# Two graph layers on 4096 nodes: first neighbours of 22 tiles gathered between the layers, the second layer's list rearranged

**Profile.** How to read it: one execution, slowest core, us unless ns; L and a number is a source line. 1 busy time by engine, 2 the same in 40 slices (tenths; PEclk the granted TensorE clock), 3 DMA queues, 4 the chain that set the end, 5 groups by cost and what they waited for, 6 DMA issues and landing times.

```text
span 687.7 us, 9719 instructions
## 1 busy us (share of the span) xinstructions
PE 465.5 (68%) x2568; PEld 387.5 (56%) x2568; DVE 421.2 (61%) x2177; ACT 291.8 (42%) x583; POOL 353.5 (51%) x347
## 2 busy tenths in 40 slices
PE   2387887877768678777767777663745746765635
PEld 1265665766657567575656677542634535554524
DVE  8744467995776668756776566541734646464624
ACT  2867566564555646575564444400211122121202
POOL 5003346775655556555655550176573747667550
PEclk9988998998988898888998788755876869688779
DMA  9968767677676776767631311133341423334231
GB/s 274 414 221 318 280 236 285 217 281 280 206 269 204 261 259 225 286 219 288 214 140 51 106 49 62 69 107 85 92 118 58 123 84 113 103 100 122 86 98 50
DMA packets 39086, 121.28 MB, mean 176 GB/s; under 512 B 7700, under 2 KB 25566, under 8 KB 34932
## 3 DMA queue, kind: packets, MB, share of 16 engines
q1 hardware_dynamic: 18772, 80.62, 31.8%
q0 software_dynamic: 16080, 35.80, 18.2%
q10 hardware_dynamic: 4176, 4.19, 1.8%
HBM read 116.13 MB, written 12.58 MB: 187 GB/s over the span
## 4 chain that ended last, share of the span: by engine, by line
PE 33%; issue 19%; DVE 16%; another core or an unknown queue 14%; ACT 12%; POOL 2%; DMA 2%; DVEq 0%; ACTq 0%; POOLq 0%; SPq 0%
PE z L1077 9%; ACT junk L833 5%; PE o L1087 4%; PE code L1020 4%; PE lists L1153 2%; PE g_rows L1153 2%; PE by_row L1010 2%; ACT G L880 2%; PE by_row L1169 1%; PE code L1038 1%; PE o L1010 1%; PE o L1169 1%; DVE prod L478 1%; POOL HJ L341 1%
## 5 line engine op out<-in xcount | busy, mean ns | idle before, releaser
L332 POOL DMA_INDIRECT HJ<-h_rows,NBR x192 | 200.6, 1045 | 198.6 <-DVE NBR L465 147.7
L341 POOL DMA_INDIRECT HJ<-h_rows,NBR x96 | 94.8, 987 | 63.9 <-DMA h_rows<-G 35.0
L833 ACT ACTIVATE junk<-A 128x2048 bf16<-128x2048 f32 x64 | 121.7, 1901 | 0.2
L1077 PEld LDWEIGHTS z<-DG,HJ 128*128 128x128 f32 x768 | 113.8, 232 | 3.8
L1077 PE MATMUL z<-DG,HJ 128*128 128x128 f32 x768 | 111.5, 313 | 0.0
L347 POOL DMA_INDIRECT HJ<-h_rows,A x47 | 48.6, 1035 | 49.8 <-DVE A L668 35.8
L1020 PE MATMUL code<-A,POW 128*128 128x256 bf16 x512 | 70.6, 292 | 2.1 <-issue 2.1
L874 ACT COPY ZT<-z 128x256 f32<-128x256 f32 x32 | 11.9, 371 | 135.1 <-remote 74.9
L478 DVE CUSTOM_DVE_ANT_0 prod<-G,HJ 128x256 f32<-128x256 f32 x160 | 64.0, 418 | 0.0
L1038 PE MATMUL code<-LST,A 128*128 128x42 f32 x216 | 35.9, 321 | 38.2 <-DVE A L653 34.8
L1038 PEld LDWEIGHTS code<-LST,A 128*128 128x128 f32 x216 | 33.2, 229 | 48.9 <-DVE A L653 42.2
(11 more groups left out here) (188 smaller groups left out, 981.2 us busy)
## 6 DMA issues: line engine op xcount, KB each, us to landing
A<-in_adj_dram SPq DMA_DIRECT2D x32, 2048.0 KB
HJ<-h_rows,NBR POOLq DMA_INDIRECT x288
X<-in_x_dram SPq DMA_DIRECT2D x4, 1024.0 KB, 10.8
h_rows<-G SPq DMA_DIRECT2D x4, 1024.0 KB, 8.7
out_dram<-junk SPq DMA_DIRECT2D x32, 128.0 KB
h_rows<-G ACTq DMA_DIRECT2D x3, 1024.0 KB
h_rows<-G ACTq DMA_DIRECT2D x1, 768.0 KB
HJ<-h_rows,A POOLq DMA_INDIRECT x47
```

The lines of the kernel that those rows point to most:

```text
L332: g.indirect_dma_start(out=HJ[:, t % SLOTS, c, :], out_offset=None, in_=table0, in_offset=bass.IndirectOffsetOnAxis(ap=NBR[:, t, c:c + 1], ...
L341: g.indirect_dma_start(out=HJF[:, t % DRING * K2 + k, :], out_offset=None, in_=table1, in_offset=bass.IndirectOffsetOnAxis(ap=NBR[:, t, k: ...
L833: checked.by(S_.activation(junk[:], A[:, t % ABUF, j * (N // 2):(j + 1) * (N // 2)], ACT.Square, accum_out=SQ[:, t, j:j + 1]))
L1077: mm = MM(bZ[:, d * P:(d + 1) * P], HJ[:, t % SLOTS, c, d * P:(d + 1) * P], DG[:, t % 2, c, :], start=c == 0, stop=c == CH - 1)
```

**Old kernel.**

| | before |
|---|---|
| time, median of 3 runs | 692.32 us (687.82 to 697.45) |
| the profiled execution's own time | 689.44 us |
| its span in the trace | 687.7 us |
| mean granted clock of TensorE | 0.823 |
| busy: PE, DVE, ACT, POOL | 465.5, 421.2, 291.8, 353.5 us |
| first layer's last gather starts | 408.3 us |
| second layer's first gather starts | 444.33 us |
| POOL's idle time before chunk gathers that VectorE's line 668 ended | 35.8 us, 9 times |
| second layer's gathers | 96 direct, 47 of chunks |

**Computes.**

```python
def L0(x, adj, weight, bias, node_w, edge_w):
    node_att = softmax(x @ node_w, axis=0)
    h = x @ edge_w
    e = where(adj > 0, h @ h.T, -9e15)
    return adj * (node_att * softmax(e, axis=1)) @ (x @ weight) + bias

def L1(H_in, A, W):
    A_ = A + eye(4096)
    d = rsqrt(A_.sum(axis=1))
    return relu((A_ * d[:, None] * d[None, :]) @ H_in @ W)

h = maximum(layernorm(x), 0);  x = x + L0(h, adj, ...)
h = maximum(layernorm(x), 0);  x = x + L1(h, adj, W1)
```

**Modification.** The neighbour list is turned round, so that the lowest block of columns comes first. For tiles 0 to 21 the first neighbour is gathered into a buffer of its own (`EA`) as soon as tiles 0 to 21 of the second table are stored, and only where its number is below 2816 (22 tiles); a factor `E0` takes the buffer as zero elsewhere, and such an edge becomes a twentieth entry of the stream's list. The second layer then issues two direct gathers for each of tiles 0 to 21 and three for each of the others. The stream's step goes from 184 to 188 edges a tile, which makes 48 chunks instead of 47. The groups in which the second table is made and stored are cut otherwise. `W` becomes a ring of 8 tiles, which makes room. Left out below: renamings of `W` in `decode`, and waits whose step numbers moved.

```diff
--- before.py
+++ after.py
@@ -39,9 +39,9 @@
 L = TOP + 4 + 2
 LO = L - KD
 K2 = 3
-L2 = L - K2
-LC = L2 + 1 + L
-STEP2 = 184
+L2 = L - K2 + 1
+LC = L2 + 1 + L + 1
+STEP2 = 188
 SLACK2 = 128
 LOW2 = [STEP2 * t // P for t in range(T)]
 HIGH2 = [(STEP2 * (t + 1) + SLACK2 - 1) // P for t in range(T)]
@@ -62,7 +62,10 @@
 ABUF = 3
 ADIAG = 3
 GRP = 8
-GROUPS = [(0, 8), (8, 16), (16, 24), (24, 30), (30, 32)]
+GROUPS = [(0, 8), (8, 15), (15, 22), (22, 30), (30, 32)]
+SOON = 22
+FREE = GROUPS[2][1] * P
+BASE = (135 + NBLK - 1) * BLK
 GW = D + 1
 EARLY = 12
 PER_I = 7
@@ -110,7 +113,7 @@
         AH = A[:].bitcast(BF16).rearrange("p b (n two) -> p b n two", two=2)[:, :, :, 1]
         HJ = sb("HJ", [P, SLOTS, CH, D])
 
-        W = sb("W", [P, T, TOP + 8])
+        W = sb("W", [P, LB, TOP + 8])
         VAL = sb("VAL", [P, T, L])
         PEN = sb("PEN", [P, T, L])
         DEG = sb("DEG", [P, T])
@@ -190,7 +193,7 @@
 
         bC = [bank("code0"), bank("code1")]
         bL, bG, bB, bW, bZ, bO = (bank(n) for n in ("lists", "g_rows", "by_row", "at_edges", "z", "o"))
-        PL = bL[:, 0:LC - L2 + LO]
+        PL = bL[:, 0:LO + 1 + L]
         BR = bB[:, 0:LO]
         WT = bW[:, 0:LO]
         PFX = bL[:, 256:256 + BATCH]
@@ -222,9 +225,11 @@
         MAT2 = af(W2 * L2).rearrange("p (c k) -> p c k", c=W2)
         TL2 = af(W2 * L2).rearrange("p (c k) -> p c k", c=W2)
         js2, ROWL = af(W2), af(W2)
+        E0 = af(T)
+        EA = af(SOON * D).rearrange("p (s d) -> p s d", s=SOON)
         YA = af(2 * D).rearrange("p (b d) -> p b d", b=2)
         HJF = HJ[:].rearrange("p s c d -> p (s c) d")
-        assert DRING * K2 + CRING <= SLOTS * CH
+        assert DRING * (K2 - 1) + CRING <= SLOTS * CH
         PL2 = [b[:, 0:W2 * LC].rearrange("p (c k) -> p c k", c=W2) for b in bC]
         PFX2, TOT2 = bC[0][:, 256:256 + T], bC[0][:, 320:320 + T]
 
@@ -255,14 +260,16 @@
         zt_ps, zt_sb, o_ps, x1, stat1, aggr1 = (sig(n) for n in ("z_product", "z_kept", "o_product", "x1", "stats1", "means1"))
         ve1, sq1, inv1, rd1, nm1 = (sig(n) for n in ("var1", "root1", "inverse1", "scale1", "negmean1"))
         h1 = sig("h1")
-        p_dve = Signal(sem("stream_placed"), 13)
+        p_dve = Signal(sem("stream_placed"), 18)
         p_ps = sem("stream_prefix")
         lst2 = sig("chunk_list_steps", 4)
         dist2, rmat2, listed2, acc2, rowl2, rt2 = (sig(n) for n in ("distance2", "rows_matrix2", "listed2", "chunks_listed", "rows_local", "edge_matrix2"))
-        own2, sum2a, row2, negc2 = (sig(n) for n in ("own_added", "direct_sum_a", "rows_listed2", "centres2"))
+        halves2 = sig("halves_added", 2)
+        row2, negc2 = sig("rows_listed2"), sig("centres2")
         gd = [sem(f"direct_gathered{i}") for i in range(DRING)]
         gc = [sem(f"chunk_gathered{i}") for i in range(CRING)]
-        stored1 = sem("table1_stored")
+        stored1 = [sem("table1_stored_first"), sem("table1_stored_last")]
+        gsoon = sem("soon_gathered")
         end_d, end_p = sem("flag_dve"), sem("flag_turned")
         ysum, yd, turned1, y_ps, y_sb, o1_ps, o1_sb, o_add = (sig(n) for n in ("direct_summed", "y_summed", "y_turned", "y_product", "y_kept", "o1_product", "o1_kept", "o1_added"))
         stored = [sem(f"out_stored{i}") for i in range(2)]
@@ -332,19 +339,28 @@
                     g.indirect_dma_start(out=HJ[:, t % SLOTS, c, :], out_offset=None, in_=table0,
                                          in_offset=bass.IndirectOffsetOnAxis(ap=NBR[:, t, c:c + 1], axis=0),
                                          bounds_check=N - 1, oob_is_err=False).then_inc(gath[t % SLOTS], 16)
-            g.wait_ge(stored1, 16 * len(GROUPS))
+            code.wait(g, T - 1)
+            checked.wait(g, T - 1)
+            g.wait_ge(stored1[0], 16 * 3)
+            for t in range(SOON):
+                g.indirect_dma_start(out=EA[:, t, :], out_offset=None, in_=table1[0:FREE, :],
+                                     in_offset=bass.IndirectOffsetOnAxis(ap=NBR[:, t, 0:1], axis=0),
+                                     bounds_check=FREE - 1, oob_is_err=False).then_inc(gsoon, 16)
+            g.wait_ge(stored1[1], 16 * (len(GROUPS) - 3))
             zt_ps.wait(g, T - 1)
             for t in range(T):
                 if t >= DRING:
                     ysum.wait(g, t - DRING)
-                for k in range(K2):
-                    g.indirect_dma_start(out=HJF[:, t % DRING * K2 + k, :], out_offset=None, in_=table1,
+                if t >= SOON:
+                    ysum.wait(g, t - SOON)
+                for k in range(t < SOON, K2):
+                    g.indirect_dma_start(out=HJF[:, t % DRING * (K2 - 1) + k - 1, :] if k else EA[:, t % SOON, :], out_offset=None, in_=table1,
                                          in_offset=bass.IndirectOffsetOnAxis(ap=NBR[:, t, k:k + 1], axis=0)).then_inc(gd[t % DRING], 16)
                 for c in range(HIGH2[t - 1] + 1 if t else 0, HIGH2[t] + 1):
                     acc2.wait(g, max(u for u in range(T) if LOW2[u] <= c))
                     if c >= CRING:
                         y_ps.wait(g, max(u for u in range(T) if LOW2[u] <= c - CRING))
-                    g.indirect_dma_start(out=HJF[:, DRING * K2 + c % CRING, :], out_offset=None, in_=table1,
+                    g.indirect_dma_start(out=HJF[:, DRING * (K2 - 1) + c % CRING, :], out_offset=None, in_=table1,
                                          in_offset=bass.IndirectOffsetOnAxis(ap=NBR2[:, c:c + 1], axis=0)).then_inc(gc[c % CRING], 16)
 
         @block.vector
@@ -384,43 +400,46 @@
 
             def top(t):
                 code.wait(v, t)
-                top8.by(V.max(W[:, t, 0:8], bC[t % 2][:, 0:BLK]))
+                if t % BATCH == 0 and t >= LB:
+                    dec.wait(v, t // BATCH - LB // BATCH)
+                top8.by(V.max(W[:, t % LB, 0:8], bC[t % 2][:, 0:BLK]))
 
...
-                dec.by(V.scalar_tensor_tensor(LST[:, ts, L2 + 1:], EI[:], -float(135 * BLK + N), WN[:], ALU.add, ALU.add))
+                dec.by(V.scalar_tensor_tensor(LST[:, ts, L2 + 1:L2 + 1 + L], EI[:], -1.0, WN[:], ALU.mult, ALU.add))
...
@@ -431,7 +450,7 @@
                 count.wait(v, b)
                 half.by(V.tensor_scalar(HALF[:, ts], CUM[:, ls, LO - 1], 0.5, -0.5, ALU.mult, ALU.add))
                 step(12 + BATCH)
-                nbrd.by(V.tensor_scalar(NBR[:, ts, 0:KD], DV[:], float(N), float(N), ALU.add, ALU.min))
+                nbrd.by(V.tensor_scalar(NBR[:, ts, 0:KD], DV[:], float(BASE), float(N), ALU.add, ALU.min))
 
             def positions(b):
 
@@ -462,7 +481,7 @@
 
             def last_neighbour(t):
                 jr.wait(v, t)
-                nbr.by(V.tensor_scalar(NBR[:, t, KD:CH], js[:], float(N), float(N), ALU.add, ALU.min))
+                nbr.by(V.tensor_scalar(NBR[:, t, KD:CH], js[:], float(BASE), float(N), ALU.add, ALU.min))
 
             def edge_matrix(t, signal):
                 row.wait(v, t)
@@ -622,26 +641,31 @@
                 p_dve.by(V.memset(ROW2, 0.0))
                 step(1)
                 p_dve.by(V.memset(MK[:, :, 0], 0.0))
-                p_dve.by(V.tensor_copy(VAL2, VAL[:, :, K2:]))
-                step(6)
+                p_dve.by(V.tensor_copy(VAL2[:, :, 0:L2 - 1], VAL[:, :, K2:]))
+                p_dve.by(V.memset(VAL2[:, SOON:, L2 - 1], 0.0))
+                p_dve.by(V.memset(E0[:, SOON:], 1.0))
+                p_dve.by(V.tensor_scalar(E0[:, 0:SOON], LST[:, 0:SOON, L2 + 1], float(FREE - BASE), None, ALU.is_lt))
+                p_dve.by(V.scalar_tensor_tensor(VAL2[:, 0:SOON, L2 - 1], LST[:, 0:SOON, L2 + 1], float(FREE - BASE), VAL[:, 0:SOON, 0], ALU.is_ge, ALU.mult))
+                p_dve.by(V.tensor_copy(LST[:, :, LC - 1], LST[:, :, L2 + 1]))
+                step(11)
                 p_dve.by(V.tensor_tensor_scan(CUM2.rearrange("p t k -> p (t k)"), MK.rearrange("p t k -> p (t k)"),
                                               VAL2.rearrange("p t k -> p (t k)"), 0.0, ALU.mult, ALU.add))
-                step(7)
+                step(12)
                 p_dve.by(V.tensor_scalar(HALF2, CUM2[:, :, L2 - 1], 0.5, -0.5, ALU.mult, ALU.add))
 
             def stream_b():
                 step = lambda k: p_dve.wait(v, 0, k)
                 v.wait_ge(p_ps, 1)
                 p_dve.by(V.tensor_tensor_scan(SX[:, 1:], TOT2, mark2[:], 0.0, ALU.add, ALU.max))
-                step(9)
+                step(14)
                 p_dve.by(V.tensor_tensor(RS2, PFX2, SX[:, 0:T], ALU.add))
-                step(10)
+                step(15)
                 p_dve.by(V.tensor_tensor(PLC2, CUM2, RS2.unsqueeze(2).broadcast_to([P, T, L2]), ALU.add))
                 p_dve.by(V.scalar_tensor_tensor(BASE2, RS2, -1.0, HALF2, ALU.mult, ALU.subtract))
                 listed.wait(v, T - 1)
-                step(11)
+                step(16)
                 p_dve.by(V.tensor_tensor(LST[:, :, 0:L2], PLC2, VAL2, ALU.mult))
-                step(12)
+                step(17)
                 v.wait_ge(c_low, 1)
```

(46 more changed lines are left out.)

**Estimate beforehand.** The prediction took GpSimd's issuing, with stalls between, to bound the kernel: 692.3 us, less 26 for fewer gathers, plus 8 for longer waits and 2 for the first layer's tail, gives 676 us, range 660 to 693 us.

**After the run.** The kernel now needs 1.2% less time.

| | before | after |
|---|---|---|
| time, median of 42 runs each | 692.64 us | 685.11 us |
| ratio, with its 95% interval | | 0.988 (0.9835 to 0.9924) |
| the profiled execution's own time, its span | 689.44, 687.7 us | 685.06, 683.3 us |
| first layer's last gather starts | 408.3 us | 409.7 us |
| last store of the second table issued | 441.9 us | 464.3 us |

The kernel is 1.2% faster, about 8 us (0.012 of 692.64 us; 5 to 11 us by the interval; the two medians differ by 7.5 us). A ratio in this document compares only those runs of the two kernels that were not in a slower state of the chip, so it can differ from the quotient of the medians. The last two rows say more than the total: the second layer became 27.0 us shorter, and began 22.6 us later.

What follows compares the result with a forecast made beforehand.

Steps and rivals of the forecast that it cites:

- Twenty-two gathers at 1.25 us end near 440 us, before the last store has landed.: Between the layers: GpSimd's idle stretch of 34.99 us takes 22 early gathers, 27.5 us, ending before the second table's last store lands.
- the term for the end of the first layer: Before the second table's last store: eight tiles instead of six add 1 us, added VectorE steps about 1 us.
- 21 gathers fewer are 26 us off the path, of which 8 us come back.: Second layer: GpSimd issues 122 gathers, 21 fewer, saving 26 us; longer waits for chunk numbers return 8 us.
- The term of 26 us: Second layer: time saved because GpSimd issues 21 fewer gathers, 22 direct ones less and one chunk more.
- The 8 us: Second layer: saving lost again, as GpSimd running ahead faster stands longer for VectorE's chunk numbers.
- Stretches such as 13.51 us before the sum, which fewer issues don't shorten.: Second layer: chunk numbers wait for earlier tiles' sums; the 13.51 us before the sum at line 822 stays despite fewer issues.
- The slower end: Early gathers hold back the second layer's first ones by 15 us, sums set the pace: about 707 us; over 2% slower, chance 0.07.

**Why the forecast was wrong.**

The forecast was 676 us, 16 us saved; about 8 us were (685.11 against 692.64 us, ratio 0.988, interval 0.9835 to 0.9924). Its direction was right and its size was not.

**The main cause.** While GpSimd issued 28 gathers in a row (the first layer's last six and the 22 early ones, from 402.11 to 438.84 us), TensorE's products became available only after up to seven times the usual interval: a product of 12 matmuls, signalled 2.68 us after the one before it at full clock, was signalled after 18.56 us (424.18 to 442.74 us), 1.4 us after the last landing. The end of the first layer waits for these signals, so the last store of the second table was issued at 464.3 instead of 441.9 us, and the second layer began 22.6 us later, at 466.9 us. That gave back most of the 27.0 us by which the second layer itself became shorter (243.4 to 216.4 us).

That the gathers are the cause is shown from both sides. Added to the kernel before, where nobody reads them, 22 such gathers alone put the last store at 464.1 us and the kernel at 715.02 against 690.63 us. With the move alone undone, and all else changed, the store was issued at 443.7 us and the kernel took 693.39 us. And with the same 22 gathers in portions of five, each after the one before had landed, the store was issued at 448.3 us and the kernel took 663.48 against 685.33 us.

Whether TensorE's matmuls ran slower, or were done and their completion was signalled late, is not settled. For slower matmuls speaks that the intervals grew alike (5.78 and 18.56 us for steps of 0.86 and 2.68 us). For late signals speaks the kernel with the 22 added gathers: there a product of 12 matmuls was signalled 0.24 us after the product before it, less than a tenth of what its matmuls take.

**"Twenty-two gathers at 1.25 us end near 440 us, before the last store has landed."** The gathers were sized right: 1.30 us each, the last ended at 439.84 us. The failing step is the one behind it, that idle time of GpSimd can be filled at no cost to others, and with it the term for the end of the first layer: 2 us were set down for it, for two more tiles in the group and the VectorE steps, and the second layer began 22.6 us later (21.0 us of that lie between the first layer's last gather and the last store). The two more tiles are in it with about 1 us (eight tiles' scaling took 3.93 us, six had taken 2.95 us).

**"21 gathers fewer are 26 us off the path, of which 8 us come back."** The term of 26 us was right: GpSimd's busy time in the second layer fell from 143.4 to 124.2 us, and 21 pauses of 0.30 us between gathers add 6.3 us, 25.5 us in all. The 8 us did not come back: the second layer was 27.0 us shorter in the traces, and GpSimd's waits for chunk numbers were 34.5 us after 35.8 us. This miss went the favourable way and hid part of the other: with 27.0 us off and 22.6 us on, the forecast's sum gives 688 us, near the 685.11 us measured.

**"Stretches such as 13.51 us before the sum, which fewer issues don't shorten."** This took as given a wait that the issues seem to make themselves. In that stretch of the kernel before, a step of two matmuls of 256 columns was signalled 5.72 us after the signal before it (509.20 to 514.93 us), where 0.87 us is usual, during an unbroken run of gathers from 492.5 to 519.8 us; the last start of these matmuls in the rows is at 504.24 us. No run broke up the gathers at this place, so this reading rests on the likeness alone.

**The slower end** named early gathers that start late or run slowly. They did neither. What hurt was their effect on another engine, so the 15 us given for it come near the 22.6 us measured only by luck.

**What was not found.** With the move undone the kernel was slower than before by 0.6 to 2.9% (the medians are 0.4% apart), so the list entries, the stream's step or the groups cost something; which of them was not tried. Why a run of gathers delays TensorE was not found either. Plain DMAs of the same size, though 12 to 14 us earlier, did not do it (a product took 2.68 us beside them), and gathers with almost no rows to move did (a product signalled after 16.25 us), which points to GpSimd's issuing or its descriptors. These two were one run each.

**What to carry to other kernels.**

An idle engine is not a free one: before gathers are put into a gap, ask which engine sets the gap's length, and whether it has matmuls to do there. Where other engines wait for TensorE, try to break a long run of GpSimd's gathers with waits for their landing; pauses of 2.5 to 4.5 us after each five here turned a loss of 21 us in the tail into one of 12 us (distances from the first layer's last gather to the last store, 54.6 and 45.3 against 33.6 us, one trace each). When a profile shows all engines idle but one, compare the times of the signals with the starts of the instructions: a product whose matmuls are listed as done may not be signalled for another 20 us.

**What the runs showed of the hardware.**

TensorE's signals came late inside a long run of GpSimd's gathers, and the granted clock doesn't show it. In the kernel before, the step of two matmuls of 256 columns was signalled 0.87 us after the signal before it at granted 1.0, 1.71 us at 0.50, and 5.72 us at 0.50 inside a long run of gathers, 6.6 times the shortest. It came up only some gathers into a run: 6 us into the run that began at 492.5 us, the interval was still 0.87 us (498.55 to 499.41 us). It was gone after the run had landed (0.87 us from 529.75 to 530.62 us). These are not shown to be speeds of the matmuls: in the kernel with the 22 added gathers two products were signalled 0.24 us apart, where the second takes 2.68 us.

The Trainium skill, in "SBUF — State Buffer" (SBUF: two separate sides), says that only GpSimd and VectorE share a port pair and that TensorE never waits on anyone there. No run here shows which path delays TensorE's signals, or that it is one of SBUF's ports. A kernel author who takes from that sentence that GpSimd's gathers leave TensorE alone is told otherwise by the measurement: a signal after 18.56 us instead of 2.68 us for the same product.

The first layer may pay as well, with only some six gathers in a run. In the kernel with the 22 added gathers, long before those began, `z` signalled 6.4 us after the signal before it (357.90 to 364.30, 368.80 to 375.21 us), where 2.68 us is usual without gathers; how much of that was waiting for its inputs was not separated.
